# Queries against recurrent states moved from VectorE products to TensorE matmuls on transposed states

**Profiler page.** How to read it: one execution, slowest core, us unless ns; L and a number is a source line. 1 busy time by engine, 2 the same in 40 slices (tenths; PEclk the granted TensorE clock), 3 DMA queues, 4 the chain that set the end, 5 groups by cost and what they waited for, 6 DMA issues and landing times.

```text
span 1740.2 us, 40962 instructions
## 1 busy us (share of the span) xinstructions
PE 1194.1 (69%) x7062; PEld 1018.7 (59%) x7062; DVE 1600.4 (92%) x14615; ACT 1544.5 (89%) x7142; POOL 57.5 (3%) x72
## 2 busy tenths in 40 slices
PE   6564748677684867758486784858768485875586
PEld 6454737575563756646375664647656364765485
DVE  4699999999999999999999999999999999998984
ACT  3599999999999999999999999999999999998972
POOL 0000000000000000000000000000000000000000
PEclk9686769889696988969698796979879697997797
DMA  5715335090623609063270805417081441807100
GB/s 120 171 34 132 75 82 124 10 198 5 146 59 71 137 8 200 2 132 76 54 154 7 192 11 117 91 40 168 5 178 28 106 102 30 178 3 165 41 2 4
DMA packets 78838, 150.38 MB, mean 86 GB/s; under 512 B 53040, under 2 KB 62192, under 8 KB 62192
## 3 DMA queue, kind: packets, MB, share of 16 engines
q1 hardware_dynamic: 78576, 147.77, 39.1%
HBM read 142.41 MB, written 5.31 MB: 85 GB/s over the span
## 4 chain that ended last, share of the span: by engine, by line
DVE 57%; issue 13%; DMA 9%; PE 8%; ACT 7%; SPq 4%; POOL 2%; POOLq 0%; DVEq 0%; ACTq 0%
DVE PR L720 14%; DVE UU L732 11%; DVE WT L726 10%; DVE HG L665 8%; DMA QB<-query_rows 7%; DVE PQ L740 6%; DVE DEL L720 5%; ACT QS L524 3%; SPq L257 2%; DMA key_rows<-KT 2%; PE acc L339 2%; PE cell_ps L365 2%; POOL KSS L292 2%; ACT SR L531 2%; SPq L247 1%
## 5 line engine op out<-in xcount | busy, mean ns | idle before, releaser
L524 ACT ACTIVATE QS<-SR,BT 128x32 f32<-128x32 f32 x4032 | 1055.8, 310 | 11.2
L720 DVE CUSTOM_DVE_ANT_0 PR<-SR,KB 128x33 f32<-128x33 f32 x4096 | 612.1, 186 | 44.4 <-ACT SR L531 31.9
L531 ACT ACTIVATE SR<-UU 128x64 f32<-128x64 f32 x2048 | 516.2, 252 | 82.8 <-DVE UU L732 57.8
L339 PE MATMUL acc<-WD,HG 128*128 128x128 f32 x2048 | 364.5, 294 | 161.1 <-DVE HG L665 157.2
L726 DVE TENSOR_TENSOR WT<-KB,DEL 128x64 f32<-128x64 f32 x2048 | 443.1, 216 | 12.1 <-issue 0.3
L732 DVE TENSOR_TENSOR UU<-QS,WT 128x64 f32<-128x64 f32 x2048 | 439.9, 215 | 1.7 <-issue 1.3
L339 PEld LDWEIGHTS acc<-WD,HG 128*128 128x128 f32 x2048 | 286.1, 195 | 241.7 <-DVE HG L665 237.3
L740 DVE TENSOR_TENSOR PQ<-SR,QB 128x128 f32<-128x128 f32 x1024 | 380.8, 372 | 11.2 <-DMA QB<-query_rows 10.8
L720 DVE DVE_READ_ACCUMULATOR2_ANT DEL<- 128x1 f32 x4096 | 328.0, 80 | 0.7
L365 PE MATMUL cell_ps<-PQ,IDENT 128*128 128x128 f32 (+1 forms) x2048 | 279.9, 277 | 0.0
L365 PEld LDWEIGHTS cell_ps<-PQ,IDENT 128*128 128x128 f32 x2048 | 266.7, 193 | 15.9 <-issue 5.3
(11 more groups left out here) (108 smaller groups left out, 1075.4 us busy)
## 6 DMA issues: line engine op xcount, KB each, us to landing
KB<-key_rows SPq DMA_DIRECT2D x256, 264.0 KB, 14.0
QB<-query_rows SPq DMA_DIRECT2D x256, 256.0 KB, 16.9
key_rows<-KT SPq DMA_DIRECT2D x64, 33.0 KB, 2.4
WU<-in_w_up SPq DMA_DIRECT2D x4, 512.0 KB, 6.8
WD<-in_w_down SPq DMA_DIRECT2D x4, 512.0 KB, 7.3
query_rows<-QT SPq DMA_DIRECT2D x64, 32.0 KB, 2.0
XA<-in_x SPq DMA_DIRECT2D x32, 32.0 KB, 2.1
out_y<-OT SPq DMA_DIRECT2D x32, 32.0 KB, 1.9
```

Of the source, the lines that this page charges most:

```text
L339: ins = pe.matmul(acc[u][:, 0:D], HG[:, e % DEEP, u, :], WD[:, e, :], start=(e == 0), stop=False)
L524: ins = act.activation(QS[:, g, :], SR[:, (t - 1) % RING, g, 0:N], ACT.Identity, scale=beta[:, hh, h, t:t + 1])
L531: act.activation(SR[:, t % RING, g_of(h), 0:N], UU[:, g_of(h), :], ACT.Tanh).then_inc(s_done, 1)
L720: ins = dve.tensor_tensor_reduce(PR[:, g, :], SR[:, (t - 1) % RING, g, :], KB[:, t, g, :], 1.0, 0.0, ALU.mult, ALU.add, DEL[:, g:g + 1])
```

**Timings so far.**

| What | Value |
|---|---|
| Time, median of 3 runs | 1740.88 us (1740.37 to 1744.03) |
| The profiled execution: time, span | 1742.06 us, 1740.2 us |
| VectorE (DVE) busy | 1600.4 us, 92% |
| ScalarE (ACT) busy | 1544.5 us, 89% |
| TensorE (PE) busy, weight loads | 1194.1 us, 69%; 1018.7 us |
| DMA moved, broadcasts of keys and of queries | 150.38 MB; 256 of 264 KB and 256 of 256 KB |

**Computes.**

```python
x = x + 0.5 * ffn(layernorm(x), ...)      # 64 experts, top 8, and a shared one
x = x + attn(layernorm(x), ...)           # the recurrent cell
x = x + 0.5 * ffn(layernorm(x), ...)      # the same weights again

# attn: 2 sequences, 1024 steps, 8 heads, a 32x32 state S per head
xp = silu(x @ W_in.T)
k_all, v_all, q_all = proj(W_k), proj(W_v), proj(W_q)
beta_all = sigmoid(proj(W_beta) + b_beta)
def step(S, inp):
    k, v, q, beta = inp
    kn = k / (norm(k) + 1e-06)
    retrieved = einsum('bhij,bhj->bhi', S, kn)
    delta = v - retrieved
    S = tanh(beta[..., None] * S + delta[..., None] * kn[..., None, :])
    Sq = einsum('bhij,bhj->bhi', S, q)
    return S, Sq * silu(Sq)
y = cell_out @ W_out.T
```

**Change tried.** The columns of the state are laid out with the two heads of a partition group interleaved and with the column of ones outside each sequence's 64, so that one step's 128 state columns are contiguous. TensorE transposes the states of four steps into PSUM (`turn`), ScalarE copies them to SBUF in two copies of 128x256 (`turned_copy`), and TensorE multiplies each transposed state with a 128x16 block of that step's queries (`ask`). The queries are projected transposed and written into the zeroed blocks by VectorE, four instructions a tile (`cell_inputs` from n = 10); they no longer go through DRAM. VectorE takes the results out of PSUM in eight copies a tile (`take`). The product with the queries, the identity matmuls and the last sums on VectorE are gone. `outer` of the second half now stands ahead of the odd slot's work. TensorE follows the same 128 slots as the other engines, and both expert accumulators share one PSUM bank, which a matmul with zeros opens.

```diff
--- before.py
+++ after.py
+WS = G * N + 4
...
-CELL_OUT_ACT, CELL_OUT_DVE = 28, (31, 40)
+CELL_OUT_ACT, CELL_OUT_DVE, CELL_OUT_PE = 15, (17, 21), 18
+BATCH = 4
+NBATCH = STEPS // BATCH
+PER_HALF = NBATCH // 2
+TURN_AT, COPY_AT, ASK_AT, TAKE_AT = 1, (4, 6), 7, (9, 10, 11, 12)
...
-        KT = sb("KT", [P, HEADS, W1])
-        QT = sb("QT", [P, M])
+        KT = sb("KT", [P, 4, 2 * N + 4])
...
-        KB = sb("KB", [P, STEPS, G, W1])
-        QB = sb("QB", [P, STEPS, G, N])
-        SR = sb("SR", [P, RING, G, W1])
+        KB = sb("KB", [P, STEPS, WS])
+        QBLK = sb("QBLK", [P, 2, STEPS, G, 4])
+        ST = sb("ST", [P, 2, BATCH, P])
+        SR = sb("SR", [P, RING, WS])
         PR = sb("PR", [P, G, W1])
+        MASK = sb("MASK", [P, 2])
...
-        PQ = sb("PQ", [P, 2, N, HALF, G])
+        WT = sb("WT", [P, 2, N, 2])
+        QS = sb("QS", [P, 2, N, 2])
+        UU = sb("UU", [P, 2, N, 2])
+        SQ = sb("SQ", [P, STEPS, G])
...
-        def g_of(h):
-            return slice(2 * h, 2 * h + 2)
+        def rows_of(tile, i, h):
+            return tile[:, i, 66 * h:66 * h + 66].rearrange("p (j g) -> p g j", g=2)
+
+        def half_of(tile, i, h):
+            return tile[:, i, 2 + 64 * h:66 + 64 * h]
...
+                    sp.wait_ge(pd, k * PD + 8)
+                    for b in range(B):
+                        sp.dma_start(key_rows[:, :, 66 * b:66 * b + 66].rearrange("s t w -> t s w"),
+                                     KT[b * STEPS:(b + 1) * STEPS, :, 2 * b:2 * b + 66]).then_inc(k_stored, 16)
+                    sp.wait_ge(k_stored, 32 * (k + 1))
...
+                            sp.wait_ge(outer_done, (k - 1) * 2 * STEPS + 2 * GRP * (r + 1))
+                        for s in range(4):
+                            steps = slice(GRP * r, GRP * r + GRP)
+                            sp.dma_start(KB[N * s:N * s + N, steps, :].rearrange("p t w -> p (t w)"),
+                                         key_rows[s, steps].rearrange("t w -> (t w)").partition_broadcast(N)).then_inc(kb_in[r], 16)
 
                     for r in range(NGRP):
...
+            pool.memset(QBLK[:], 0.0).then_inc(q_cleared, 1)
...
+                if e == 0:
+                    pe.matmul(acc_ps[:, 0:2 * D], IDENT[:], ZERO[:], start=True, stop=False)
                 for u in us:
                     if e < EC:
-                        pe.wait_ge(gated, 2 * (k * EC + e) + 2)
-                        ins = pe.matmul(acc[u][:, 0:D], HG[:, e % DEEP, u, :], WD[:, e, :], start=(e == 0), stop=False)
+                        ins = pe.matmul(acc[u], HG[:, e % DEEP, u, :], WD[:, e, :], start=False, stop=False)
                     else:
-                        ins = pe.matmul(acc[u][:, 0:D], HSH[:, u, :], WSD[:], start=False, stop=True)
+                        ins = pe.matmul(acc[u], HSH[:, u, :], WSD[:], start=False, stop=(u == us[-1]))
                 ins.then_inc(down_done, 1)
...
+            def turn(j, b):
+
+                if j > 0 or b > 0:
+                    pe.wait_ge(turned_copied, 2 * (j * NBATCH + b))
+                pe.wait_ge(s_done, j * 2 * STEPS + 2 * BATCH * (b + 1) + 2)
+                for i in range(BATCH):
+                    ins = pe.transpose(turned_ps[:, P * i:P * i + P], SR[:, (b * BATCH + i) % RING, 2:130], IDENT[:])
+                ins.then_inc(turned, 1)
+
+            def ask(j, b):
+
+                if b == 0:
+                    pe.wait_ge(pd, (j + 1) * PD)
+                if b % PER_HALF == 0 and j + b > 0:
+                    pe.wait_ge(sq_taken, 4 * (2 * j + b // PER_HALF))
+                pe.wait_ge(turned_copied, 2 * (j * NBATCH + b + 1))
+                for i in range(BATCH):
+                    t = b * BATCH + i
+                    ins = pe.matmul(asked_ps[:, 16 * (t % HALF):16 * (t % HALF) + 16], ST[:, b % 2, i, :],
+                                    QBLK[:, j % 2, t, :, :], start=True, stop=True)
+                ins.then_inc(asked, 1)
...
+            def background(k, slot):
+                if ffns(k):
+                    for number, first, span, sums_at in passes(k):
+                        if slot == first:
+                            start_pass(number)
+                        for e in range(CH):
+                            if slot == chunk_slot(first, span, e):
+                                chunk(number, e)
+                for j, batches, at in ((k - 2, range(NBATCH - 1, NBATCH), 0), (k - 1, range(NBATCH - 1), 2 * BATCH)):
+                    for b in batches:
+                        if there(j) and slot == at + 2 * BATCH * b * (at > 0) + TURN_AT:
+                            turn(j, b)
+                        if there(j) and slot == at + 2 * BATCH * b * (at > 0) + ASK_AT:
+                            ask(j, b)
...
             def iteration(k):
...
+                for slot in range(2 * STEPS):
+                    background(k, slot)
...
-                g = 2 * h + hh
-                ins = act.activation(QS[:, g, :], SR[:, (t - 1) % RING, g, 0:N], ACT.Identity,
+                ins = act.activation(QS[:, h, :, hh], half_of(SR, (t - 1) % RING, h).rearrange("p (j g) -> p g j", g=2)[:, hh, :], ACT.Identity,
                                      scale=beta[:, hh, h, t:t + 1])
                 if hh == 1:
                     ins.then_inc(bs_done, 1)
 
             def new_state(j, t, h):
                 act.wait_ge(u_done, j * 2 * STEPS + 2 * t + h + 1)
-                act.activation(SR[:, t % RING, g_of(h), 0:N], UU[:, g_of(h), :], ACT.Tanh).then_inc(s_done, 1)
+                act.activation(half_of(SR, t % RING, h), UU[:, h, :, :].rearrange("p j g -> p (j g)"), ACT.Tanh).then_inc(s_done, 1)
+
+            def turned_copy(j, b, half):
+                act.wait_ge(turned, j * NBATCH + b + 1)
+                if half == 0 and j * NBATCH + b >= 2:
+                    act.wait_ge(asked, j * NBATCH + b - 1)
+                act.copy(ST[:, b % 2, 2 * half:2 * half + 2, :].rearrange("p i m -> p (i m)"),
+                         turned_ps[:, 256 * half:256 * half + 256]).then_inc(turned_copied, 1)
 
             def background(k, slot):
+                for j, batches, at in ((k - 2, range(NBATCH - 1, NBATCH), 0), (k - 1, range(NBATCH - 1), 2 * BATCH)):
+                    for b in batches:
+                        for half in range(2):
+                            if there(j) and slot == at + 2 * BATCH * b * (at > 0) + COPY_AT[half]:
+                                turned_copy(j, b, half)
...
+                elif n >= 10:
+                    g = n - 10
+                    b, rows = g // 2, slice(STEPS * (g // 2), STEPS * (g // 2) + STEPS)
...
+                    dve.tensor_scalar(QBLK[rows, k % 2, :, g, :].rearrange("p t s -> p s t"),
+                                      query_ps[rows, :].rearrange("p (s b t) -> p s b t", b=B, t=STEPS)[:, :, b, :],
+                                      MASK[rows, g % 2:g % 2 + 1], None, ALU.mult).then_inc(pd, 1)
...
-                for g in (2 * h, 2 * h + 1):
-                    ins = dve.tensor_tensor_reduce(PR[:, g, :], SR[:, (t - 1) % RING, g, :], KB[:, t, g, :], 1.0, 0.0,
-                                                   ALU.mult, ALU.add, DEL[:, g:g + 1])
+                for hh in range(2):
+                    g = 2 * h + hh
+                    ins = dve.tensor_tensor_reduce(PR[:, g, :], rows_of(SR, (t - 1) % RING, h)[:, hh, :], rows_of(KB, t, h)[:, hh, :],
+                                                   1.0, 0.0, ALU.mult, ALU.add, DEL[:, g:g + 1])
                 ins.then_inc(delta_done, 1)
 
             def outer(j, t, h):
                 dve.wait_ge(delta_done, n_of(j, t, h))
-                dve.tensor_tensor(WT[:, g_of(h), :], KB[:, t, g_of(h), 0:N],
-                                  DEL[:, g_of(h)].unsqueeze(2).to_broadcast([P, 2, N]), ALU.mult).then_inc(outer_done, 1)
+                dve.tensor_tensor(WT[:, h, :, :], half_of(KB, t, h).rearrange("p (j g) -> p j g", g=2),
+                                  DEL[:, 2 * h:2 * h + 2].unsqueeze(1).to_broadcast([P, N, 2]), ALU.mult).then_inc(outer_done, 1)
 
             def add(j, t, h):
                 dve.wait_ge(outer_done, n_of(j, t, h))
                 dve.wait_ge(bs_done, n_of(j, t, h))
-                dve.tensor_tensor(UU[:, g_of(h), :], QS[:, g_of(h), :], WT[:, g_of(h), :], ALU.subtract).then_inc(u_done, 1)
-
...
+                dve.tensor_tensor(UU[:, h, :, :], QS[:, h, :, :], WT[:, h, :, :], ALU.subtract).then_inc(u_done, 1)
+
+            def take(j, half, s):
+
+                dve.wait_ge(asked, j * NBATCH + PER_HALF * (half + 1))
+                rows = slice(N * s, N * s + N)
+                dve.tensor_copy(SQ[rows, HALF * half:HALF * half + HALF, :],
+                                asked_ps[rows, :].rearrange("p (t g s) -> p t g s", g=G, s=4)[:, :, :, s]).then_inc(sq_taken, 1)
...
+                for s in range(4):
+                    if there(k - 1) and slot == STEPS + TAKE_AT[s]:
+                        take(k - 1, 0, s)
```

(119 more changed lines are left out.)

46 lines of the change are left out of this document (15 added, 31 removed).

**Outcome.** New time over old: 1.0773, so slower.

The changed kernel takes 1876.38 us (median of 4 runs, 1875.41 to 1878.01) against 1741.09 us in the runs beside it: the ratio is 1.0773, with a 95% interval of 1.0760 to 1.0787, or 135 us slower. The profiled execution took 1878.01 us, with a span of 1876.2 us.

A forecast was written before the change was run, and what follows sets the result against it. The recurrence between VectorE and ScalarE, both nearly full, was taken to bound the kernel. Product gain and copies came out about even over 16 tiles; 12 us from the queries' DMA gave 1741 - 12, about 1729 us, range 1670 to 1790.

The forecast's parts named there:

- About 8 us a tile is won: VectorE in the recurrence: removing the product with the queries wins about 8 us a tile of its 14.1 us.
- had little room: ScalarE in the recurrence: 32 copies a tile out of PSUM, priced at 8.6 us, of which about 8 is paid.
- VectorE gains a dozen small instructions a tile: VectorE, in each tile: a dozen small new instructions are added; the prediction gave them no size.
- I put off the path: TensorE: row sums are traded for transposes and small matmuls, taken to be off the path, with no size given.
- 12 us from the queries' DMA: First tile's key wait saves perhaps 6 us; query broadcasts gone at tile borders, a guess of 6 us in all.
- The other side: ScalarE full throughout: 512 copies of 0.27 us cost 138 us, time near 1820 us; chance of slower 0.37.

**Why the prediction was wrong.**

I predicted 1729 us and a gain; the kernel took 1876.38 us, a loss of 135 us. The main cause: the work taken off VectorE was hardly on the path (24 us came back for 211 us of products), and about half of what was put in its place was. Leaving the product out of the old kernel alone gave 24 us (1716.00 us). In the new kernel ScalarE's copies cost 70 us (1806.18 us without them), VectorE's new small instructions 34 us (1841.96 without them), and waits for TensorE at the tile borders 30 us (1846.09 with the same work in another order). With all three gone the kernel took 1737.01 us, so they account for 139 us. Against the 24 us gained stand some 160 us lost, and 21 of these stay open. Three rows of the timeline before, beside those shown there, belong to the first point below: two deltas of the first half and the second half's tanh.

```profile
874.65 0.18 DVE L720 CUSTOM_DVE_ANT_0 PR<-SR,KB 128x33 f32<-128x33 f32 x1
...
874.93 0.24 ACT L531 ACTIVATE SR<-UU 128x64 f32<-128x64 f32 x1
...
876.18 0.18 DVE L720 CUSTOM_DVE_ANT_0 PR<-SR,KB 128x33 f32<-128x33 f32 x1
```

- "About 8 us a tile is won" by taking away a product that holds VectorE 0.22 us in each of 64 steps. This is the step that failed first. The term was 128 us and measured 24, or 1.6 us a tile. I had seen that the loop from delta to delta stays, and then took half of the product by feel, where the rows gave the answer. In the step that the rows of the kernel before show, the first half's tanh runs on ScalarE from 874.29 to 874.55, and the next delta of that half cannot start before it ends. The product ran on VectorE from 874.31 to 874.53, and the second difference after it let the delta start at 874.65. Without the product the delta could come at best right behind the tanh, some 0.07 us earlier (874.65 less 874.55, less the 0.03 us that the run without the product shows from a tanh's end to the delta). In that run a step took 1.48 us from delta to delta instead of 1.53: the tanh ended at 899.99 and the delta started at 900.02.
- ScalarE "had little room", and about 8 us a tile of copies, 128 us in all, is paid. The direction was right and the size too high: 70 us in all, 4.4 us a tile, 0.14 us a copy against the 0.25 us that one holds the engine (508 of the 512 were left out). In steps 8 to 31 of a tile, copies and gain nearly cancel: 38.06 us before, 38.47 after.
- "VectorE gains a dozen small instructions a tile", with no price. They stand between delta and outer product or ahead of a difference, on the path that the product was not on. A block write took 646 ns and a take 287 ns; with most of them left out, some 70 us of busy time, 34 us were gone.
- TensorE's work "I put off the path". By busy share it had room (77% after). But it follows the slots now, and ScalarE and VectorE take their work in order: a late `up`, transpose or answer stops a silu, a copy or a take, and with it the tanh or the difference behind. At one border TensorE worked at 0.50 of its clock for 5.7 us with 1.7 us of matmuls with queries ahead of the pass, and VectorE's delta waited 2.66 us. The stretch at half clock around that border was 44.2 us long, against 30.6 before the change, and no run priced it by itself. Starting the pass first moved that wait to the takes (1876.46 us, no gain); putting the takes five slots later as well, seven behind their place in the changed kernel, removed most of it (1846.09 us). The Trainium skill says, in TensorE: Matmul & The Clock Gate, section "What's actually happening", that the engine's default state is throttled and that activity releases the throttle; the trace agrees as far as it goes, with 0.50 through 13 us in which TensorE was busy for 5.76, and 1.00 behind a stretch in which it was busy for 5.64 of 5.7 us.
- 12 us from the queries' DMA. The wait for the first tile's keys fell from 9.3 to 5.4 us, but the first tanh started at 63.24 us instead of 62.27, and the first tile, from its first tanh to the next tile's, took 100.1 us instead of 95.8, so nothing was won at the start. VectorE's waits for query broadcasts, 10.8 us before, are gone too; the run without the product kept them, and no run shows what their end is worth.
- The other side, that ScalarE is full and the copies cost 138 us, came near the measured loss by accident: 66 us of loss remain without any copy.

The Trainium skill's Perfetto Trace Analysis, section "Identifying the Most-Contended Engine", says to optimise first the engine of highest occupancy. Here that was VectorE at 92%, and 960 products of 0.22 us, 211 us of its time, gave 24 us; the measurement decides, and in a loop between two engines the occupancy did not tell which instruction was on the path.

About 21 us, between 1737.01 and 1716.00 us, were not isolated. They do not lie in the smooth steps 8 to 31 of a tile (37.61 against 37.74 us) but at its start and where TensorE's results are taken; the trace shows waits for TensorE there, but no run took them away.

**What to carry to other kernels.**

In a loop that two engines pass back and forth, price an instruction by its place: ask what the next delta waits for, and whether the instruction runs beside that. One that fills the wait for the other engine is nearly free (here 24 of 211 us came back), and a small one that stands between receiving and handing on can cost about half of its time even on an engine that is idle 15% (34 of some 70 us). When an engine that ran free is put into a fixed order with others, price its latest moment (here the start of a pass at half clock) and leave slots between a result and whoever takes it in order; moving one side alone only moves the wait.

**What the runs showed of the hardware that I had not expected.**

Writing the query blocks on VectorE took 646 ns for 64x256 elements, where the product of keys and norms over 128x256, also out of PSUM, took 0.42 us in the same trace. The block write goes to addresses 16 elements apart; whether one of its strides costs the time was not tried. The 128x256 copies out of PSUM on ScalarE took 354 ns, and the next instruction mostly started 0.25 us after their start. The Trainium skill's ScalarE: Activation LUTs, section "What ACT_TABLE_LOAD costs", gives 186 ns + 0.833 ns an element for an ACTIVATE with immediate scale and bias, and about 93 ns of overlap. For 256 elements that is an estimate of 399 ns, and of 306 ns from start to start; the trace, whose record is a COPY, is 45 and some 55 ns below them.
